# The first loads of a decoder layer reordered: own_kv ahead of own_q, the own keys turned ahead of value 0

**Profiler page.** The page is one execution under the profiler, slowest core; times in us unless marked ns, Lnnn a source line. Parts: engine busy times, 40 slices in busy tenths (PEclk is TensorE's granted clock), DMA queues, the critical chain, the costliest instruction groups (busy, mean ns, idle before and its releaser), DMA issues.

```text
span 172.4 us, 2841 instructions; the slowest of 8 cores (167.2 to 172.4 us)
## 1 busy us (share of the span) xinstructions
PE 161.8 (94%) x1114; PEld 142.2 (83%) x1114; DVE 119.1 (69%) x194; ACT 73.9 (43%) x168; POOL 3.0 (2%) x9
## 2 busy tenths in 40 slices
PE   7764998999999999999999999999899999999993
PEld 7533487989989959899999999888799999976883
DVE  2108335896996597998985997960955868685772
ACT  2104053936736611153538419562464090909110
POOL 0100000000000003000000000000000000000010
PEclk9999699999999999999999999999999999999999
DMA  5899999999827987999997986799949855000001
GB/s 119 137 330 336 355 350 319 303 346 347 297 55 254 402 304 207 312 318 333 288 280 283 254 288 243 235 234 311 377 188 243 302 213 221 2 0 0 4 0 61
DMA packets 8365, 40.73 MB, mean 236 GB/s; under 512 B 1184, under 2 KB 1696, under 8 KB 4128
## 3 DMA queue, kind: packets, MB, share of 16 engines
q1 hardware_dynamic: 8352, 40.55, 72.5%
HBM read 40.28 MB, written 0.26 MB: 235 GB/s over the span
## 4 chain that ended last, share of the span: by engine, by line
PE 64%; DMA 14%; DVE 11%; ACT 4%; issue 3%; SPq 3%; ACTq 0%
PE psum L716 22%; DMA raw<-in_out 7%; PE psum L706 7%; DMA raw<-in_value 6%; PE psum L694 5%; PE psum L696 5%; PE psum L695 5%; DVE split_lo L409 4%; PE psum L678 3%; PE psum L836 3%; PE psum L793 3%; PE psum L874 3%; SPq L225 2%; DVE probs L428 2%; PE psum L744 2%
## 5 line engine op out<-in xcount | busy, mean ns | idle before, releaser
L409 DVE TENSOR_TENSOR split_lo<-raw,split_hi 128x1024 fp32r<-128x1024 f32 x28 | 33.9, 1219 | 5.7 <-ACT split_hi L284 5.7
L284 ACT ACTIVATE split_hi<-raw 128x1024 fp32r<-128x1024 f32 x28 | 29.1, 1049 | 6.7 <-DMA raw<-in_out 3.7
L716 PE MATMUL psum<-ctx,raw 128*128 128x128 f32 x256 | 30.8, 275 | 0.0
L716 PE MATMUL psum<-xT,raw 128*128 128x128 f32 x256 | 29.9, 275 | 0.0
L716 PEld LDWEIGHTS psum<-ctx,raw 128*128 128x128 f32 x256 | 29.7, 192 | 0.1
L716 PEld LDWEIGHTS psum<-xT,raw 128*128 128x128 f32 x256 | 29.4, 192 | 0.2
L311 ACT ACTIVATE xprobs<-xprobs,xnmax 128x128 f32<-128x128 f32 x32 | 12.5, 392 | 30.0 <-DVE xnmax L465 30.0
L293 ACT ACTIVATE probs<-probs,nmax 128x128 f32<-128x128 f32 x32 | 10.2, 390 | 11.1 <-DVE nmax L430 11.1
L694 PE MATMUL psum<-split_hi,head_hi 128*128 128x512 f32 x28 | 12.5, 446 | 0.0
L706 PE MATMUL psum<-raw,xT 128*128 128x512 f32 (+1 forms) x24 | 9.6, 530 | 2.2 <-DMA raw<-in_own_q 2.2
L706 PE MATMUL psum<-raw,ctx 128*128 128x512 f32 x16 | 9.0, 714 | 2.3 <-DMA raw<-in_value 2.3
(11 more groups left out here) (113 smaller groups left out, 239.3 us busy)
## 6 DMA issues: line engine op xcount, KB each, us to landing
raw<-in_key SPq DMA_DIRECT2D x8, 1024.0 KB, 14.0
raw<-in_query SPq DMA_DIRECT2D x8, 1024.0 KB, 7.2
raw<-in_out SPq DMA_DIRECT2D x8, 1024.0 KB, 7.8
raw<-in_value SPq DMA_DIRECT2D x7, 1024.0 KB, 10.8
pos<-in_pos SPq DMA_DIRECT2D x8, 256.0 KB, 12.6
raw<-in_own_q SPq DMA_DIRECT2D x4, 256.0 KB, 7.9
raw<-in_value SPq DMA_DIRECT2D x2, 512.0 KB, 11.3
raw<-in_own_out SPq DMA_DIRECT2D x1, 1024.0 KB, 16.8
```

Of the source, the lines that this page charges most:

```text
L284: nc.scalar.activation(half_of(split_hi, PLACE[m] % SPLIT, half), half_of(raw, m % RAW, half), ACT.Copy).then_inc(s_hi, 1)
L409: nc.vector.tensor_tensor(half_of(split_lo, PLACE[m] % SPLIT, half), half_of(raw, m % RAW, half), half_of(split_hi, PLACE[m] % SPLIT, half ...
L716: ins = nc.tensor.matmul(dst[:, h * P:(h + 1) * P], weights, rows[:, c, :], start=c == 0, stop=c == DC - 1)
```

**Starting point.**

| | us |
|---|---|
| median of 3 runs | 172.36 |
| lowest and highest | 171.70, 173.35 |
| the profiled execution's own time | 174.16 |
| its span, slowest core (core 0) | 172.4 |
| spans of all eight cores | 167.2 to 172.4 |
| TensorE busy, share of the span | 161.8, 94% |
| VectorE busy, share of the span | 119.1, 69% |
| ScalarE busy, share of the span | 73.9, 43% |
| DMA, bytes and mean rate | 40.73 MB, 236 GB/s |

**Task.**

```python
x = x + own_attention(layernorm(x), w_qkv, w_o)          # (8, 128, 512)
x = x + cross_attention(layernorm(x), ctx_4096, mask, position_bias, ln_weight, w_q, w_k, w_v, w_out)
x = x + layernorm(x) @ sum(alphas * bases, axis=0).T

def own_attention(x, w_qkv, w_o):
    q, k, v = split(x @ w_qkv, (512, 128, 128))
    q, k = rope(q), rope(k)                                # cos and sin tables
    k, v = repeat(k, 4), repeat(v, 4)
    scores = where(causal, q @ k.T / 4, -inf)
    return (softmax(scores) @ v) @ w_o

def cross_attention(h, ctx, mask, bias, ln_weight, w_q, w_k, w_v, w_out):
    r = h * rsqrt(mean(h * h) + eps) * ln_weight
    q, k, v = r @ w_q.T, ctx @ w_k.T, ctx @ w_v.T          # 4096 columns each
    p = softmax(where(mask, q @ k.T + bias, -inf))
    return h + (where(mask, p, 0) @ v) @ w_out.T
```

**Change tried.** own_kv is loaded first and in one piece, own_q behind it in two halves. The small tables (cos, sin, pair) are loaded ahead of all matrices and the causal mask behind value 0, with a semaphore of its own. ctx is loaded behind own_q. TensorE projects own_kv, runs two fillers, projects own_q without fillers between its chunks, turns the own keys, projects value 0, and then turns the own queries. VectorE rotates and splits the keys before the queries, and makes the first half of `kdiag` before the low parts of queries and context. ScalarE makes the second high part of the keys before that of the context. The fillers read a tile of their own, and four instead of three stand behind the turning of the rows.

```diff
--- before.py
+++ after.py
@@ -49,14 +49,14 @@
 PROBS = 3
 POS = 4
 WSUM = 4
-WARM_START, WARM_ROWS, WARM_CHUNK, WARM_END = 9, 3, 1, 6
+WARM_START, WARM_ROWS, WARM_QUERY, WARM_END = 9, 4, 2, 6
 
 FILL = {0: [("key", 5)], 1: [("value", 5)], 2: [("key", 6)], 3: [("value", 6)], 4: [("key", 7)], NG: [("value", 7)]}
 
 
 def matrix_order():
 
-    order = [("own_q", 0), ("own_kv", 0), ("value", 0), ("key", 0), ("key", 1), ("value", 1), ("key", 2), ("value", 2)]
+    order = [("own_kv", 0), ("own_q", 0), ("value", 0), ("key", 0), ("key", 1), ("value", 1), ("key", 2), ("value", 2)]
     order += [("key", 3), ("own_out", 0), ("value", 3), ("key", 4), ("value", 4)]
     for i in range(NG + 2):
         order += [("query", i)] * (i < NG) + ([("out", i - 2)] if 2 <= i < NG else []) + FILL.get(i, [])
@@ -69,7 +69,7 @@
 SPLITS = [m for m in range(NM) if MATRICES[m][0] == "out" or MATRICES[m][0] == "value" and 0 < MATRICES[m][1] < NG - 1]
 PLACE = {m: n for n, m in enumerate(SPLITS)}
 PROJECTED = [m for m in MATRICES if m[0] in ("key", "value", "query")]
-LOADS = {("own_q", 0): 4, ("own_kv", 0): 2, ("value", 0): 2}
+LOADS = {("own_kv", 0): 1, ("own_q", 0): 2, ("value", 0): 2}
 EARLY = [NUMBER[m] for m in LOADS]
 
 
@@ -103,6 +103,7 @@
         meanvar = sb("meanvar", [P, 3, 2], F32)
         var_eps, rstd = (sb(n, [P, 3], F32) for n in ("var_eps", "rstd"))
         vones = sb("vones", [P, SKV, VW], F32)
+        warm = sb("warm", [P, P], F32)
         nmax, rsum = (sb(n, [P, SKV, REP], F32) for n in ("nmax", "rsum"))
         mask = sb("mask", [P, P], U8)
         madd = sb("madd", [P, P], F32)
@@ -160,13 +161,13 @@
         busyPS = bank[3]
 
 
-        s_x, s_ident, s_const, s_ctx, s_mask, s_lnw, s_ffn = (sem(n + "_loaded") for n in ("x", "ident", "const", "ctx", "mask", "lnw", "ffn"))
+        s_x, s_ident, s_const, s_causal, s_ctx, s_mask, s_lnw, s_ffn = (sem(n + "_loaded") for n in ("x", "ident", "const", "causal", "ctx", "mask", "lnw", "ffn"))
         s_early = {m: [sem(f"matrix{m}_part{n}_loaded") for n in range(LOADS[MATRICES[m]])] for m in EARLY}
         s_raw = [sem(f"raw_loaded{i}") for i in range(RAW)]
         s_pos = [sem(f"pos_loaded{i}") for i in range(POS)]
         s_stored = sem("out_stored")
         s_hi, s_lo, s_used = sem("hi_made"), sem("lo_made"), sem("matrix_used")
-        s_fill, s_madd, s_valid, s_ones = (sem(n) for n in ("eps_filled", "mask_made", "valid_made", "ones_made"))
+        s_fill, s_madd, s_valid, s_ones, s_warm = (sem(n) for n in ("eps_filled", "mask_made", "valid_made", "ones_made", "warm_filled"))
         s_chi, s_clo = sem("context_hi"), sem("context_lo")
         s_ln = [sem(f"ln{i}_steps") for i in (1, 2, 3)]
         s_rstd = [sem(f"ln{i}_rstd") for i in (1, 2, 3)]
@@ -233,13 +234,14 @@
 
                 sp.dma_start(x[:], d["x"]).then_inc(s_x, 16)
                 sp.dma_start(const[:, 0:P], d["const"][:, 0:P]).then_inc(s_ident, 16)
+                sp.dma_start(const[:, 2 * P:], d["const"][:, 2 * P:]).then_inc(s_const, 16)
                 for m in range(NM):
                     load_matrix(m)
                     matrix = MATRICES[m]
                     if matrix == ("own_q", 0):
-                        sp.dma_start(const[:, P:], d["const"][:, P:]).then_inc(s_const, 16)
-                    if matrix == ("own_kv", 0):
                         sp.dma_start(ctx[:].rearrange(flat), d["ctxT"]).then_inc(s_ctx, 16)
+                    if matrix == ("value", 0):
+                        sp.dma_start(const[:, P:2 * P], d["const"][:, P:2 * P]).then_inc(s_causal, 16)
                     if matrix == ("value", 2):
                         sp.dma_start(lnw[:], d["lnw"]).then_inc(s_lnw, 16)
                         sp.dma_start(mask[:], d["mask"]).then_inc(s_mask, 16)
@@ -332,12 +334,12 @@
                 by_window = lambda rows: rows[:].rearrange("p (w n) i -> p w (n i)", n=2)
                 nc.scalar.preload_act_table(ACT.Exp)
                 rows_out(1)
+                act.wait_ge(s_khi, 1)
+                nc.scalar.activation(kparts[:, :, 2], kparts[:, :, 0].bitcast(F32), ACT.Copy).then_inc(s_khi, 1)
                 act.wait_ge(s_ctx, 16)
                 nc.scalar.activation(cT_hi[:].rearrange(flat), ctx[:].rearrange(flat), ACT.Copy).then_inc(s_chi, 1)
                 act.wait_ge(s_rotq, 1)
                 nc.scalar.activation(qparts[:, :, 0:2, :], by_window(rotq).unsqueeze(2).to_broadcast([P, NWIN, 2, WIN]), ACT.Copy).then_inc(s_qhi, 1)
-                act.wait_ge(s_khi, 1)
-                nc.scalar.activation(kparts[:, :, 2], kparts[:, :, 0].bitcast(F32), ACT.Copy).then_inc(s_khi, 1)
                 values_out(0)
                 for n in range(NWIN // DC):
                     act.wait_ge(s_qturn, n + 1)
@@ -517,6 +519,7 @@
                                             wT_hi[:, :, o * P:(o + 1) * P].bitcast(F32), ALU.subtract).then_inc(s_wlo, 1)
 
 
+                nc.vector.memset(warm[:], 1.0).then_inc(s_warm, 1)
                 nc.vector.memset(vones[:], 1.0).then_inc(s_ones, 1)
                 dve.wait_ge(s_x, 16)
                 row_stats(0, x[:], 0)
@@ -524,21 +527,14 @@
 
                 own_q = ownQ_PS.rearrange("p (h i) -> p h i", i=HD)
                 own_k, own_v = (ownKV_PS[:, n * SKV * HD:(n + 1) * SKV * HD].rearrange("p (j i) -> p j i", i=HD) for n in range(2))
-                dve.wait_ge(s_used, NUMBER[("own_q", 0)] + 1)
+                dve.wait_ge(s_used, NUMBER[("own_kv", 0)] + 1)
                 dve.wait_ge(s_const, 16)
                 dve.wait_ge(s_rstd[0], 1)
-                rotated(rot1[:, 0:SH, :], own_q, SH, cos, s_rot1)
-                for even, odd in ((0, 1), (1, 0)):
-                    rotated(rot2[:, 0:SH, even::2], own_q[:, :, odd::2], SH, sin[:, even::2], s_rot2)
-                dve.wait_ge(s_rot1, 1)
-                dve.wait_ge(s_rot2, 2)
-                nc.vector.tensor_tensor(rotq[:], rot1[:, 0:SH, :], rot2[:, 0:SH, :], ALU.add).then_inc(s_rotq, 1)
-                dve.wait_ge(s_used, NUMBER[("own_kv", 0)] + 1)
                 rotated(rot1[:, SH:, :], own_k, SKV, cos, s_rot1)
                 for even, odd in ((0, 1), (1, 0)):
                     rotated(rot2[:, SH:, even::2], own_k[:, :, odd::2], SKV, sin[:, even::2], s_rot2)
-                dve.wait_ge(s_rot1, 2)
-                dve.wait_ge(s_rot2, 4)
+                dve.wait_ge(s_rot1, 1)
+                dve.wait_ge(s_rot2, 2)
                 nc.vector.tensor_tensor(krot[:], rot1[:, SH:, :], rot2[:, SH:, :], ALU.add).then_inc(s_krot, 1)
                 dve.wait_ge(s_krot, 1)
                 krot2 = krot[:].unsqueeze(2).to_broadcast([P, SKV, 2, HD])
@@ -546,15 +542,23 @@
                 nc.vector.tensor_scalar(vones[:, :, 0:HD], own_v, rstd[:, 0:1], None, ALU.mult).then_inc(s_kvcopy, 1)
                 dve.wait_ge(s_khi, 1)
                 nc.vector.tensor_tensor(kparts[:, :, 1], krot2, kparts[:, :, 0].bitcast(F32), ALU.subtract).then_inc(s_klo, 1)
+                dve.wait_ge(s_used, NUMBER[("own_q", 0)] + 1)
+                rotated(rot1[:, 0:SH, :], own_q, SH, cos, s_rot1)
+                for even, odd in ((0, 1), (1, 0)):
+                    rotated(rot2[:, 0:SH, even::2], own_q[:, :, odd::2], SH, sin[:, even::2], s_rot2)
+                dve.wait_ge(s_rot1, 2)
+                dve.wait_ge(s_rot2, 4)
+                nc.vector.tensor_tensor(rotq[:], rot1[:, 0:SH, :], rot2[:, 0:SH, :], ALU.add).then_inc(s_rotq, 1)
+                dve.wait_ge(s_kturn, 1)
+                for h in range(2):
+                    ins = nc.vector.tensor_scalar(kdiag[0:WROWS, 0:SKV // 2, h, :], ownKT_PS[0][0:WROWS, :].rearrange("p (j k) -> p j k", k=P), pair[0:WROWS, h:h + 1], None, ALU.mult)
+                ins.then_inc(s_kdiag, 1)
                 dve.wait_ge(s_qhi, 1)
                 nc.vector.tensor_tensor(qparts[:, :, 2], rotq[:].rearrange("p (w n) i -> p w (n i)", n=2), qparts[:, :, 0].bitcast(F32), ALU.subtract).then_inc(s_qlo, 1)
                 dve.wait_ge(s_chi, 1)
                 nc.vector.tensor_tensor(cT_lo[:].rearrange(flat), ctx[:].rearrange(flat), cT_hi[:].rearrange(flat).bitcast(F32), ALU.subtract).then_inc(s_clo, 1)
-                dve.wait_ge(s_kturn, 1)
-                for h in range(2):
-                    ins = nc.vector.tensor_scalar(kdiag[0:WROWS, 0:SKV // 2, h, :], ownKT_PS[0][0:WROWS, :].rearrange("p (j k) -> p j k", k=P), pair[0:WROWS, h:h + 1], None, ALU.mult)
-                ins.then_inc(s_kdiag, 1)
-
+
+                dve.wait_ge(s_causal, 16)
                 own_max(0)
                 kT_out(0)
                 own_max(1)
@@ -680,9 +684,8 @@
 
                 def keep_busy(n):
 
-                    ones = vones[:].rearrange(flat)[:, 0:P]
                     for _ in range(n):
-                        nc.tensor.matmul(busyPS[:, 0:P], ones, ones, start=True, stop=True)
+                        nc.tensor.matmul(busyPS[:, 0:P], warm[:], warm[:], start=True, stop=True)
 
                 def columns(t, m, c):
```

(11 more changed lines are left out.)

**Predicted.** TensorE bounds the kernel once own-attention begins, loads before that. Gains of 2.9 us (cores with slow value 0) or 0.9 us (others), against a possible 1.5 us clock loss, were averaged to 1.2 us off 172.36: 171.2 us, range 169.4 to 172.9.

**Outcome.** Faster: a run takes 1.2% less time than it did.

| | before | after |
|---|---|---|
| median, us | 172.79 (15 runs) | 170.41 (15 runs) |
| lowest and highest, us | 171.05, 173.50 | 169.95, 171.44 |
| ratio after to before | | 0.9882, 95% interval 0.9858 to 0.9905 |
| spans of the cores in the profiled execution, us | 167.2 to 172.4 | 165.9 to 169.3 |

What follows compares the result with a forecast made beforehand.

Steps and rivals of the forecast that it cites:

- TensorE sets the end once the own-attention steps begin: From the own-attention steps on, TensorE bounds the kernel with a full clock; whatever it starts earlier there, the end gains.
- The turning of the own keys goes into the wait for value 0: Opening: the 1.04 us turning moves ahead of value 0; a core without the slow value 0 gains 0.9 us.
- The slow value 0: First value projection: 5.37 us after a 2.32 us wait, 3.67 us at full clock; a core with it gains 2.9 us.
- own_kv begins at about 10.0 us and value 0 lands near 17.0 us: Opening loads: own_kv runs about 10.0 to 11.8 us; 64 KB less ahead of value 0 saves only about 0.2 us.
- The long first wait: Start: TensorE waits about 3 us; a low clock over own_kv and own_q costs 1.5 us, value 0 starts near 18.5.
- 1.2 us off the median: Whole kernel: averaging slowest cores of both kinds, the forecast takes 1.2 us off the median of 172.36 us.

**Why the prediction was right, and what it sized wrongly.**

The main cause of the gain: TensorE reaches the first cross-attention key projection (key 0) earlier, and from there both kernels take the same 146.5 us on the mean. In the profiled executions it began at 21.0 us instead of 22.8 on the mean of the cores. In the timed ones, which are more typical, the mean span of the slowest core fell from 170.8 us to 168.8, and that of all cores from 168.8 to 167.5. Two things of about equal size make it up. First, the granted clock hardly ever falls in the opening any more: cores with a mean clock of 0.99 or less went from 41 of 144 to 3 of 120. Second, the cores with an undisturbed clock end earlier too, at 167.5 us on the mean against 168.2, since the own keys are turned ahead of the first value projection (value 0). With the loads and the projections reordered but the keys left behind value 0, the ratio to the kernel before was 0.9937, about 1.1 us, and the clock was kept; the early keys bring the other 0.9 us of the whole change's 0.9882. The intervals reach 0.8 us to either side, so the split is rough. With own_kv ahead of own_q, the own keys ahead of value 0 and the fillers moved, but the pieces of the loads and the mask as before, the ratio was 0.9906.

- *TensorE sets the end once the own-attention steps begin, so what it starts earlier there the end gets.* Right: the time from key 0 to the end was 146.1 to 147.3 us on the eight cores before and 146.2 to 147.0 us after.
- *The turning of the own keys goes into the wait for value 0 and takes about 0.9 us off every core.* Right within the noise. With the keys put back behind value 0 the kernel had a ratio of 0.9937 instead of 0.9882, about 0.95 us of 172.8; the cores with an undisturbed clock lost 0.6 us on the mean (168.1 against 167.5).
- *The slow value 0 becomes fast, since with the keys ahead of it only half a microsecond of waiting is left.* Right in the outcome: in the profile after it takes 3.60 to 3.77 us on all cores, where the kernel before took 5.37 us on two. The reason was incomplete, and here the forecast was lucky: the early keys were not needed for it. With them put back, the clock was low on only 2 of 80 cores. The waits for own_kv, own_q and value 0, now short and with matmuls between them (1.68, 1.06 and 0.38 us on one core), are enough. That the clock is worth something by itself is shown by six fillers ahead of value 0 in the kernel before: value 0 in 3.67 us at an unchanged landing, ratio 0.9946.
- *own_kv begins at about 10.0 us and value 0 lands near 17.0 us.* This step failed. In the profile after own_kv begins at 7.1 to 9.2 us, and value 0 begins with no idle time at 14.3 to 16.6 us, so it had landed by then on every core. With the keys put back, the cores with the slower loads waited for value 0 until 15.8 to 16.3 us only (on one core its second half came at 19.0); before the change they waited until 17.0 to 17.3. The forecast counted bytes against the time at which the second quarter of own_q had come; own_kv came earlier than that sum. The sum of bytes moved gives no reason: by 10 us the cores with slower loads had moved at a mean rate of 141 to 159 GB/s before and 134 to 136 GB/s after. Nor do the larger pieces: with the order changed and the old pieces kept, own_kv began at 6.5 to 7.9 us and ran without a break, so its second half too had come within another microsecond. Why it lands so early when it is loaded first was not settled.
- *The long first wait may lower the clock over own_kv and own_q, at 1.5 us, and value 0 then starts near 18.5 us.* As a mechanism this is real, but the change mostly avoids it. With the six fillers behind the row turning and behind own_kv left out, 40 of 80 cores had the lowered clock, and the ratio went back to 0.9971; own_kv and own_q then took 7.09 us in one stretch on three cores and 8.06 and 8.24 us on two, instead of 5.7 us (1.97 and 3.70), so the price is 1.4 to 2.6 us. The start of 18.5 us does not follow from the forecast's own terms, which give 16.5 + 1.5 = 18.0 us. With only the larger pieces in the kernel before, own_q was waited for up to 3.1 us, 50 of 64 cores had the lowered clock, and the ratio was 1.0004. The forecast expected a first wait of about 3 us; in the kernel after it was at most 2.3 us, with 1.1 us of fillers ahead of it, and 117 of 120 cores kept the clock.
- *1.2 us off the median.* The mis-sized term: measured were 2.4 us between the medians, 2.0 us by the ratio. The forecast took cores with a gain of 2.9 us and of 0.9 us, which halfway is 1.9 us, and ended at 1.2; the rest, some 0.7 us, is the deduction for a low clock at the start, and that came on 3 of 120 cores at most. That halfway fits so well is partly luck, as nothing gave the weights: the slowest core was one with a lowered clock in 13 of 18 executions of the kernel before, and in 10 of 21 at another time. The forecast gave a chance of 0.38 to a gain of over 1%, which came, and 0.54 to a change within 1%.

The page "TensorE: Matmul & The Clock Gate" of the Trainium skill says, in its section on the clock gate, that a hardware monitor sets the clock by how busy the array has been, between two levels only, and that the moment of the switch varies from run to run with the phase of that monitor. On the variation the traces agree: before the change a wait of 2.32 us was followed by the lowered clock on one core and a wait of 2.07 us on another was not, while a third lost it behind 1.97 us.

**What to carry to other kernels.**

When an engine waits for loads at the start, cut one long wait into several short ones by giving it the smallest matrix first and work that depends on it (here the projection of 256 columns and the turning of the keys) while the next matrix lands, and keep fillers ahead of the longest wait that is left. Larger pieces of the first load alone can cost what they win: here they made waits of up to 3.1 us, and the ratio stayed at 1.0004. A loss that strikes one core in four at random set the time of this program on eight cores in 23 of 39 executions, so size it by the slowest core and count the cores of many executions instead of reading one.

**What the runs showed of the hardware.**

- The lowered clock comes behind waits of much the same length with and without effect. In one execution of the kernel before with only the pieces of own_q and own_kv made larger, core 3 waited 3.10 us for own_q and then had a granted clock of 0.66, with two matmul records at 1.79 us; core 4 waited 3.11 us and kept 1.00:

```profile
5.68 0.83 PE L685 MATMUL psum<-vones 128*128 128x128 f32 x6
9.62 1.10 PE L706 MATMUL psum<-raw,xT 128*128 128x512 f32 x2 [3.11 <-DMA raw<-in_own_q]
...
10.77 1.02 PE L706 MATMUL psum<-raw,xT 128*128 128x512 f32 x2
```

```profile
10.00:15.00 5.00, 5.00 (x20) 3.08 (x19) 1.00 (x2) 0.63 (x1) 0.00 (x0) 1.00 0.97 302
```

  In the kernel after, core 1 waited 2.27 us for own_kv and its clock stayed at 1.00 too:

```profile
5.91 1.06 PE L688 MATMUL psum<-warm 128*128 128x128 f32 x8
9.23 1.97 PE L707 MATMUL psum<-raw,xT 128*128 128x256 f32 x8 [2.27 <-DMA raw<-in_own_kv]
```

```profile
10.00:15.00 5.00, 5.00 (x18) 2.88 (x17) 1.91 (x7) 1.05 (x2) 0.00 (x0) 1.00 0.96 309
```

  How often it falls is what the program can change: 28% and 22% of the cores before (in two sets of executions), 2.5% after, 50% without the fillers, 78% with only the larger pieces.
- The eight cores get their first loads unevenly. In the first 10 us four cores of the kernel before moved 141 to 159 GB/s on the mean and four 175 to 200; after the change four moved 134 to 136 and four 181 to 195. In both traces one of cores 0 and 1, one of 2 and 3, one of 4 and 5 and one of 6 and 7 is a slower one, and the rates of the two add up to nearly the same: 334 to 342 GB/s before, 317 to 329 after. The slower cores were 0, 3, 4 and 7 before and 1, 3, 5 and 6 after, so it is not always the same ones. The split is not in every trace: with the new order and the old pieces all eight moved 119 to 149 GB/s. Value 0 begins 1.0 to 2.3 us later on the slower cores after the change (15.97 to 16.56 us against 14.29 to 14.95).
